# Decoder layer, attention phase: where the fp16 halves of the next batch's normalised rows are made, kept and transposed

### What is the reference?

```python
def _L0_attn_ref(x, Wq, Wk, Wv, memory, memory_norm, memory_weight):
    q, k, v = x @ Wq.T, x @ Wk.T, x @ Wv.T          # 1024, 256 and 256 columns
    qh = q.reshape(b, s, N_QUERY, N_HEAD, D_HEAD)   # 4 x 8 heads of 32
    ...
    scores = jnp.einsum('bsqhd,bthd->bqhst', qh, kh) * scale
    probs = jax.nn.softmax(scores, axis=-1)
    a_dot = jnp.einsum('bqhst,bthd->bsqhd', probs, vh)
    sigma_q = jax.nn.elu(q.reshape(b, s, N_QUERY, D_KV))
    a_mem = sigma_q @ memory / (sigma_q @ memory_norm)
    w = jax.nn.sigmoid(memory_weight)
    return a_dot * (1.0 - w) + a_mem * w
...
x = x + _L0_attn_ref(_layernorm(x, axis=-1), ...)
x = x + ...   # a long convolution phase, then a feed-forward phase
```

### What was edited?

- The four high halves of the next batch are made in the projection stages q1, q2, v0 and v1 (in the first batch q4, q5, v0, v1) instead of group 6, each into a buffer of its own (`xs` twice, `rq` twice).
- The low halves are written in place over the normalised rows in `xin`. Two are made in q2 and q3 (first batch q5, q6), two in group 6 at steps 0 and 2.
- All four row tiles are normalised in q0 and q1 instead of q0 to q3.
- The transposes of the high halves are issued in groups 0 to 3, those of the first two low halves in groups 0 and 1, and those of the last two in group 7. Each row tile has its own semaphore.
- Since the low halves lie in `xin`, its rows are reloaded after their transposes: tiles 0 and 1 in group 4, tiles 2 and 3 at the start of the next batch.

```diff
-XN_AT = {(6, 0): 0, (6, 1): 1, (6, 2): 2, (6, 3): 3}
-NORM_AT = {"q0": (0,), "q1": (1,), "q2": (2,), "q3": (3,)}
+NORM_AT = {"q0": (0, 1), "q1": (2, 3)}
+HI_FIRST = {"q4": 0, "q5": 1, "v0": 2, "v1": 3}
+LO_FIRST = {"q5": 0, "q6": 1}
+HI_AT = {"q1": 0, "q2": 1, "v0": 2, "v1": 3}
+LO_AT = {"q2": 0, "q3": 1}
+LO_LAST = {(6, 0): 2, (6, 2): 3}
...
-        halves_of = [xs[:, :, :], rq[:, :, :].bitcast(F16)]
+        hi_of = [xs[:, 0, :], xs[:, 1, :], rq[:, 0, :].bitcast(F16), rq[:, 1, :].bitcast(F16)]
+        lo_of = [xin[:, st, :].bitcast(F16)[:, 0:D] for st in range(NS)]
...
             def batch(b, has_prev, has_next):
-                if has_next:
-
+                if has_next and not has_prev:
                     sp.wait_ge(xn_lo_done, NS * (b + 1))
-                    load_rows(b + 1)
+                    load_rows(b + 1, range(NS))
+                if has_next and has_prev:
+                    for st in (2, 3):
+                        sp.wait_ge(xT_in[st], 32 * (b + 1))
+                    load_rows(b + 1, (2, 3))
...
                 for g in range(NG):
-                    if g == 7 and has_next:
-                        sp.wait_ge(pr_filled, (b + 1) * 12)
-                        turn(b + 1, halves_of[0], 0)
                     sp.wait_ge(freed, b * FILLS + AT["rows", g])
                     sp.dma_start(qs[3 * DH:3 * DH + 1, 4 * g:4 * g + 4, :], mrow[:, g % 2, :]).then_inc(ms_in[g % 2], 16)
+                    if g < NS and has_next:
+                        sp.wait_ge(pr_filled, (b + 1) * 12)
+                        turn_hi(b + 1, hi_of[g], g)
+                        if g < 2:
+                            turn_lo(b + 1, lo_of[g], g)
+                    if g == 4 and b + 2 < nb:
+                        for st in (0, 1):
+                            sp.wait_ge(xT_in[st], 32 * (b + 2))
+                        load_rows(b + 2, (0, 1))
                     if g == 7 and has_next:
-                        for st in range(1, NS):
-                            turn(b + 1, halves_of[st % 2], st)
+                        for st in (2, 3):
+                            turn_lo(b + 1, lo_of[st], st)
...
+                    if has_next and stage in (HI_AT if has_prev else HI_FIRST):
+                        st = (HI_AT if has_prev else HI_FIRST)[stage]
+                        if st == 2:
+                            act.wait_ge(sum_done, 8 * (b + 1))
+                        xn_hi(b + 1, hi_of[st], st)
...
-                        if has_next and (g, t) in XN_AT:
-                            st = XN_AT[g, t]
-                            act.wait_ge(xT_in[st % 2], 16 * (NS * (b + 1) + 2 * (st // 2)))
-                            if st == 1:
-                                act.wait_ge(sq_done, 8 * (b + 1))
-                            xn_hi(b + 1, halves_of[st % 2], st)
...
+                        if stage in (LO_AT if has_prev else LO_FIRST):
+                            st = (LO_AT if has_prev else LO_FIRST)[stage]
+                            xn_lo(b + 1, lo_of[st], hi_of[st], st)
...
-                        if has_next and (g, t) in XN_AT:
-                            st = XN_AT[g, t]
-                            xn_lo(b + 1, halves_of[st % 2], st)
+                        if has_next and (g, t) in LO_LAST:
+                            st = LO_LAST[g, t]
+                            xn_lo(b + 1, lo_of[st], hi_of[st], st)
```

More of the change, by code:

```diff
@@ L186, in attention_phase @@
         xn_lo_done = sem("a_xn_lo_done")
-        xT_in = [sem(f"a_xT_in{i}") for i in range(2)]
+        xT_in = [sem(f"a_xT_in{i}") for i in range(NS)]
         mem_in = sem("a_mem_in")
@@ L257, in _, with load_rows, turn_hi, turn_lo @@
             W_rows = W_T.rearrange("(k p) e -> p k e", p=P)
-            def load_rows(b):
-                for st in range(NS):
+            def load_rows(b, sts):
+                for st in sts:
                     sp.dma_start(xin[:, st, :], x[b, st * P:(st + 1) * P, :]).then_inc(xin_in[st], 16)
[L263 to L269, removed]
+            def turn_hi(n, half, st):
+                sp.wait_ge(xn_hi_done, n * NS + st + 1)
+                sp.dma_start_transpose(xT_hi[:, :, st * P:(st + 1) * P], half).then_inc(xT_in[st], 16)
+            def turn_lo(n, half, st):
+                sp.wait_ge(xn_lo_done, n * NS + st + 1)
+                sp.dma_start_transpose(xT_lo[:, :, st * P:(st + 1) * P], half).then_inc(xT_in[st], 16)
+            load_rows(0, range(NS))
             sp.dma_start(ident[:, :], ident_in).then_inc(const_in, 16)
@@ L278, in _ @@
             for st in range(NS):
-                turn(0, first_halves(st), st)
+                turn_hi(0, first_halves(st)[:, 0, :], st)
+                turn_lo(0, first_halves(st)[:, 1, :], st)
             def half_of(rows, part):
@@ L424, in batch @@
                 scored = {}
-                for i in range(2):
-                    pe.wait_ge(xT_in[i], 16 * NS * (b + 1))
+                for i in range(NS):
+                    pe.wait_ge(xT_in[i], 32 * (b + 1))
                 def score_max(g, chunk, c):
@@ L586, in _, with xn_hi @@
             nc.scalar.activation(mem_hi[:, :, :], mem[:, :, 0:DKV + 1], ACT.Copy, scale=M_S).then_inc(mem_halves, 1)
-            def xn_hi(n, halves, st):
+            def xn_hi(n, half, st):
                 act.wait_ge(norm_done, n * NS + st + 1)
-                nc.scalar.activation(halves[:, 0, :], xin[:, st, :], ACT.Copy, scale=XN_S).then_inc(xn_hi_done, 1)
+                nc.scalar.activation(half, xin[:, st, :], ACT.Copy, scale=XN_S).then_inc(xn_hi_done, 1)
             for st in range(NS):
-                xn_hi(0, first_halves(st), st)
+                xn_hi(0, first_halves(st)[:, 0, :], st)
             weights_hi(0)
@@ L707, in normalise, with xn_lo @@
                 nc.vector.tensor_scalar(xin[:, st, :], xin[:, st, :], mv[:, st, 0:1], rstd[:, st:st + 1], ALU.subtract, ALU.mult).then_inc(norm_done, 1)
-            def xn_lo(n, halves, st):
+            def xn_lo(n, lo, hi, st):
                 dve.wait_ge(xn_hi_done, n * NS + st + 1)
-                nc.vector.scalar_tensor_tensor(out=halves[:, 1, :], in0=xin[:, st, :], scalar=XN_S, in1=halves[:, 0, :],
+                nc.vector.scalar_tensor_tensor(out=lo, in0=xin[:, st, :], scalar=XN_S, in1=hi,
                                                op0=ALU.mult, op1=ALU.subtract).then_inc(xn_lo_done, 1)
@@ L721, in _ @@
             for st in range(NS):
-                xn_lo(0, first_halves(st), st)
+                xn_lo(0, first_halves(st)[:, 1, :], first_halves(st)[:, 0, :], st)
             weights_lo(0)
```

### What does the profiler show before the change?

One profiled execution on the slowest core, in us unless ns is written; L12 is line 12 of the kernel. 1 busy time (PEld: TensorE's weight loads), 2 busy tenths in 40 slices (PEclk: granted clock), 3 DMA queues, 4 the chain that ended last, 5 costly groups with the idle time before them and its releaser, 6 DMA issues. The chain is left out here.

```text
span 6610.8 us, 100688 instructions
## 1 busy us (share of the span) xinstructions
PE 6437.6 (97%) x34564; PEld 2911.9 (44%) x34564; DVE 5308.6 (80%) x6957; ACT 2924.6 (44%) x3826; POOL 3715.0 (56%) x2011
## 2 busy tenths in 40 slices
PE   6999999999999999999799999999999999999899
PEld 3434444434444444444344444444444444444344
DVE  6667766666776666776699999999999999998787
ACT  3454444444444444544454444444444444444111
POOL 2565555565545555545566766766666666666000
PEclk9999999999999999999899999999999999999999
DMA  4222122222212222212222222222222222222677
GB/s 120 76 66 57 44 61 76 76 68 58 51 52 76 76 71 58 58 48 66 69 74 87 80 72 86 80 71 87 81 72 86 81 75 83 81 77 71 155 186 175
DMA packets 433694, 526.38 MB, mean 80 GB/s; under 512 B 232752, under 2 KB 333616, under 8 KB 433264
## 3 DMA queue, kind: packets, MB, share of 16 engines
q1 hardware_dynamic: 433264, 520.36, 27.4%
HBM read 305.30 MB, written 147.29 MB: 68 GB/s over the span
## 5 line engine op out<-in xcount | busy, mean ns | idle before, releaser
L396 POOL TENSOR_TENSOR a_base<-a_base,a_probs 128x1024 f32<-128x1024 f32 x512 | 1221.1, 2420 | 634.4 <-PE a_ps L530 571.1
L1070 POOL TENSOR_TENSOR c_z<-c_z 128x1024 f32<-128x1024 f32 (+1 forms) x512 | 1096.4, 2141 | 845.6 <-DVE c_z L1345 825.3
L738 DVE TENSOR_REDUCE a_max<-a_ps 128x1 f32<-128x512 f32 x2048 | 1329.3, 685 | 170.7 <-PE a_ps L436 167.6
L1133 PE MATMUL c_y<-c_u_hi,c_toe 128*128 128x512 f16 x3584 | 1359.2, 379 | 8.2 <-DVE c_z L1345 4.8
L1134 PE MATMUL c_y<-c_u_lo,c_toe 128*128 128x512 f16 x3584 | 1359.1, 379 | 0.0
L1135 PE MATMUL c_y<-c_u_hi,c_toe 128*128 128x512 f16 x3584 | 1359.1, 379 | 0.0
L654 ACT ACTIVATE a_probs<-a_score 128x1024 f32<-128x1024 f32 x768 | 771.5, 1024 | 455.3 <-PE a_score L518 420.3
L1345 DVE TENSOR_TENSOR c_z<-c_y,c_cT 128x512 f32<-128x512 f32 x1024 | 679.7, 682 | 178.4 <-PE c_y L1135 173.7
L1224 ACT ACTIVATE c_u_hi<-c_u 128x1024 f16<-128x1024 f32 x512 | 539.9, 1054 | 600.8 <-DVE c_u L1319 591.3
L1337 DVE TENSOR_TENSOR c_u_lo<-c_u,c_u_hi 128x1024 f16<-128x1024 f32 x512 | 760.7, 1495 | 3.0 <-ACT c_u_hi L1224 3.0
L436 PE MATMUL a_ps<-a_ks,a_qs 96*128 96x512 f16 x2048 | 747.3, 382 | 4.5 <-issue 2.3
(11 more groups left out here) (160 smaller groups left out, 9815.9 us busy)
## 6 DMA issues: line engine op xcount, KB each, us to landing
c_toe<-toeplitz_halves SPq DMA_DIRECT2D x64, 704.0 KB, 5.3
a_xin<-in_x SPq DMA_DIRECT2D x64, 512.0 KB, 5.4
a_xres<-in_x SPq DMA_DIRECT2D x32, 1024.0 KB, 5.7
a_qs<-a_qk_hi SPq DMA_DIRECT2D x512, 64.0 KB, 2.0
x_rows<-a_xres SPq DMA_DIRECT2D x32, 1024.0 KB, 4.4
c_xr<-x_rows SPq DMA_DIRECT2D x64, 512.0 KB, 6.9
c_cT<-in_ctx_T SPq DMA_DIRECT2D x64, 512.0 KB, 3.5
c_cr<-in_ctx SPq DMA_DIRECT2D x64, 512.0 KB, 5.1
```

Of the source, the lines that this page charges most:

```text
L396: nc.gpsimd.tensor_tensor(base[:, g % 2, heads, :], base[:, g % 2, heads, :], block_of(g, t)[:, heads, :], ALU.add).then_inc(added, 1)
L738: nc.vector.reduce_max(maxima[:, g % 2, chunk, c:c + 1], bank[:, :], AX_X).then_inc(freed, 1)
L1070: nc.gpsimd.tensor_tensor(zz[:, :, 0:width], zz[:, :, 0:width], zz[:, :, width:2 * width], ALU.add).then_inc(tree_step, 1)
L1133: nc.tensor.matmul(out[:, :], w_hi, hi[:, cols], start=first, stop=False, skip_group_check=True)
```

### How fast was the old version?

| | before |
|---|---|
| median of 3 runs | 6613.72 us (6612.63 to 6616.23) |
| profiled execution, its own time | 6612.65 us |
| span of the profile | 6610.8 us |
| TensorE busy (PE) | 6437.6 us, 97% |
| VectorE busy (DVE) | 5308.6 us, 80% |
| ScalarE busy (ACT) | 2924.6 us, 44% |
| GpSimd busy (POOL) | 3715.0 us, 56% |

### What did the forecast say?

TensorE was taken to bound most of a batch, a chain over GpSimd its end. Saving 1.3 + 0.3 = 1.6 us in 15 batches gives 24 us, less 1 us: 6613.7 - 23 = 6590.7 us, range 6573 to 6607 us.

### What happened to the run time?

The edit cost 0.51% of the run time.

| | before | after |
|---|---|---|
| median of 6 runs | 6612.33 us | 6646.22 us |
| lowest, highest | 6609.55, 6616.23 us | 6643.77, 6646.99 us |
| ratio, 95% interval | 1 | 1.0051 [1.0040, 1.0061] |
| span of the profiled execution | 6610.8 us | 6644.4 us |

The kernel became slower by 33.9 us. First the head of the page of the kernel after.

A forecast was written before the change was run, and what follows sets the result against it.

The forecast's parts named there:

- The work moved into q0 to q3, v0 and v1: Projection stages: VectorE and ScalarE are half idle there, so moved work costs nothing except 1 us for the first batch.
- Four high and two low halves and the buffer wait leave groups 6 and 7: End of a batch: about 1.3 us from GpSimd's sums plus 0.3 us from ScalarE's shorter chain, 1.6 us a batch.
- the buffer wait: Group 7: ScalarE waits 2.19 us for a transpose before reusing its buffer; nothing counted for it alone.
- The excess of 1.97 us: GpSimd's four sums: 11.29 us in group 6 against 9.32 in group 7, put down to contention with low halves.
- Transposes in groups 0 to 3 are free: Groups 0 to 3: the moved transposes meet nearly idle DMA queues; no cost counted.
- The strongest way to the other side: q1 to q3: VectorE frees projection banks late, TensorE stalls about 2.5 us a batch; about 6628 us; slower given 0.09.

### Why the kernel became slower, and where the prediction went wrong

The kernel took 6646.22 us against 6612.33 us, ratio 1.0051 [1.0040, 1.0061]; 6591 us had been forecast, within 6573 to 6607.

**The main cause.** ScalarE's high halves in q1 and q2 and VectorE's low halves in q2 and q3 together delay VectorE's first score maximum of the projection stage q4 from 3.48 to 5.97 us after the stage's start. TensorE's three small PSUM banks for side products are full by then, and it waits up to 2.19 us for this maximum in each of 14 batches. The stretch from q4 to v0 is 2.36 us longer in all of them, 14 x 2.36 = 33 us in all. With the high halves moved into ScalarE's idle time and the two low halves moved to groups 0 and 1, all else as changed, the stretch was back (33.34 us) and the kernel took 6609.85 us. With only the low halves moved it took 6611.83 us, with only the high halves moved 6613.26 us: each edit alone takes away most of the loss. In all these kernels only that part of the delay is lost by which the first maximum begins later than 3.61 us into q4; it began at 2.74 us with both edits, which leaves 0.87 us of room, and at 3.92 and 4.32 us with one of them.

**How 2.5 us come together.** In a q stage ScalarE copies the finished bank's high half (`qk_hi`) and takes the exponentials, VectorE makes the low half `qk_lo` and the rest of the elu, GpSimd adds, ScalarE copies the result (sigma), and only then comes the next stage's `qk_hi`. This loop took 5.12 us before (`qk_hi` of q2 at 1457.97, of q3 at 1463.09) in a stage of 5.2 us. It was nearly full, though of its three engines none was busy for more than 5.85 of 10 us. A high half of 1.04 us behind the sigma copy does not fit. The low half adds twice: 0.41 us more on VectorE than the normalisation it replaced (1.22 against 0.81 us), and 0.42 us on GpSimd, whose sum took 2.18 instead of 1.76 us. With nothing beside it the sum took 1.26 us. From `qk_hi` of q1 to that of q2 it is now 5.98 instead of 5.24 us (a high half), from there to that of q3 6.46 instead of 5.12 us (a high half and the longer sum), and from there to the maximum 0.41 us more (a low half for a normalisation): 0.74 + 1.34 + 0.41 = 2.49 us.

The Trainium skill, SBUF — State Buffer, section "SBUF: two separate sides", says that a VectorE instruction with two SBUF inputs and a GpSimd instruction that reads SBUF lock each other out for the whole instruction. The trace agrees for the low half: GpSimd's sum is shown from 0.17 us after the low half's start and ends 1.13 us after its end, somewhat less than its undisturbed 1.26 us.

**The clock.** In six of the 14 batches the granted clock fell to 0.50 (1.2 GHz) as TensorE took up work again after the stall, at 1.67 us each: 10 us more. In the other eight a stall of the same kind brought no fall, and in the kernels whose stretch was at most 0.70 us longer there was none in any of these batches. The Trainium skill, TensorE: Matmul & The Clock Gate, section "HAM oscillation — how this bites in real kernels", describes a kernel whose matmuls start at half clock behind each of its waits of about 3 to 5 us for a DMA. The trace agrees that a wait can be followed by half clock, but here one of 1.9 to 2.2 us was enough in the six batches. Why six of 14 were hit is open.

**Point by point.**

- "The work moved into q0 to q3, v0 and v1 falls where both engines are half idle", at no cost: this is the step that failed. It cost 2.36 us in each of 14 batches, and 4.03 us in the six where the clock fell. Busy times of 3.12 us for VectorE and 4.29 us for ScalarE in 10 us were right but say nothing of a loop through three engines behind TensorE. The start times of `qk_hi` in the timeline before, 5.12 us apart in a stage of 5.2 us, would have said it.
- Four high and two low halves and the buffer wait leave groups 6 and 7, worth 1.6 us a batch: this missed too. 0.33 us came. The four sums of group 6 became shorter by 0.86 us (11.29 to 10.43), not by 1.3, and not all of that reached TensorE. From the closing sum products of group 6 to those of group 7 TensorE needed 0.83 us less, 0.6 us of it the wait for GpSimd's sums, which is gone. Up to those of group 6 it needed 0.50 us more: VectorE ran both remaining low halves back to back, the second on GpSimd's first sum (3.48 instead of 2.36 us), and ScalarE waited 1.87 us for the sum behind it. With these two low halves out of group 6 as well, it took 13.47 instead of 14.03 us.
- The term was also larger than it could be. With no halves at all in these groups they take 25.66 us against 26.55 before, so 0.89 us was the most to be had. The excess of 1.97 us in GpSimd's sums was real (9.30 us once alone), but it showed on TensorE only as a wait of 0.6 us; that the turn-taking of TensorE and ScalarE covers the rest is likely and not shown by itself.
- Transposes in groups 0 to 3 are free: right, these groups kept their lengths to 0.02 us.
- The strongest way to the other side, a TensorE stall of about 2.5 us from VectorE's late freeing in q1 to q3, 6628 us: the stall came, with 2.36 us, but in q4. The banks were those of the side products and not the projection's, ScalarE's high halves had a part of like size (left alone in the q stages they put the first maximum off by 1.18 us, the low halves alone by 1.58 us), and the loss was larger than the 14 us forecast for this case, since the assumed gain stayed away and the clock fell. A chance of 0.09 for slower was far too low.

### What carries over to other kernels?

Idle time of an engine is no room by itself: before work is put into it, measure the loop of hand-overs through it against the length of the stage, and put the work into the wait inside the loop (here the 3 us in which ScalarE waits for GpSimd's sum), not at its end. What a stretch can gain can often be read beforehand from an iteration without the work in question, here the last batch, whose groups 6 and 7 took 25.66 us. Two small additions to a chain with a little room cost more together than the sum of each alone (2.36 against 0.31 + 0.70 us), as each alone still has all of the room, here 0.87 us.

### What did the runs show of the hardware?

A stall of 1.9 to 2.2 us was followed by a fall of the granted clock to half in 6 of 14 batches of the same work, which raised its cost from 2.36 to 4.03 us there. In the same kernel, waits of 0.7 us never did that in these batches. And GpSimd's sum of 128x512 elements took 1.26 us alone, 1.76 us beside a normalisation and 2.18 us beside a low half. The step between the last two, 0.42 us, is that between VectorE's own instructions (0.81 and 1.22 us): in these stages the extra length of VectorE's instruction was passed on in full to GpSimd's sum and to what waits for it.
